# Second batch's projections placed around the first scores, maxima turned inside a part, two FFN rows turned early, last biases one step later

### What does this kernel compute?

```python
x = x + attention(layernorm(x))   # 32 heads of 16, ALiBi bias, causal softmax, projections with bias
x = x + moe(layernorm(x))         # 3 experts (tanh, gelu, silu), 2 per batch, gates from the first token
x = x + mlp(layernorm(x))         # silu gate of 1376, the smaller half by size set to 0, times up, down
x = x + moe(layernorm(x))         # the same weights again
```

### What does the change do?

For the first batch's scores: parts 0 and 1 of the second batch now come before all eight groups, part 2 after them, then the turning of the maxima, and part 3 after that; VectorE does residues 0 and 1 before the maxima and residues 2 and 3 after them, and VectorE rather than ScalarE copies the second batch's turned rows. In the later batches the maxima are turned between the two halves of part 3. ScalarE copies the maxima ahead of part 3 and sends the first of the three row blocks itself. FFN 1 turns rows 0 and 1 during the last attention, into banks 5 and 4, with their copies and low halves there; GpSimd takes the low part of the first second-layer weight, VectorE mixes row 0 before the last residual additions, and one logit comes later. In both FFNs the biases of the last row are added after the low halves of the last row are taken, ahead of the last sum, and not a step before.

```diff
--- before.py
+++ after.py
@@ -473,7 +473,7 @@
 
 
         HT_BANK, Y_BANK, AT_BANK = 6, 7, (4, 5)
-        FIRST_HT_BANK = 5
+        FIRST_HT_BANKS = (5, 4)
         PROD_BANK = (6, 7, 6)
         CHECK_BANK = 7
         gate_ps = ps[:, 0:3, :].rearrange("p b n -> p (b n)")[:, 0:I]
@@ -498,6 +498,9 @@
                 eng.dma_start(stack[t:TROWS:len(TERMS), hs, :],
                               cuts[side, half, term[side]].rearrange("(d h) t -> d h t", d=HD)
                               ).then_inc(scat[half].sem, 16)
+
+        def send_maximum(eng, m):
+            eng.dma_start(qst[SROWS + m:SROWS + m + 1, :, :], nmaxT[m * H:(m + 1) * H, :]).then_inc(nm_in.sem, 16)
 
         def row_banks(b):
             return first_rows if b == 0 else work
@@ -551,9 +554,8 @@
 
             def send_maxima(b):
                 need(sp, nmT_ok, b, 1)
-                for m in range(MAX_PARTS):
-                    sp.dma_start(qst[SROWS + m:SROWS + m + 1, :, :],
-                                 nmaxT[m * H:(m + 1) * H, :]).then_inc(nm_in.sem, 16)
+                for m in range(1, MAX_PARTS):
+                    send_maximum(sp, m)
 
             def load_experts(w_in, raw, here, es):
                 for e in es:
@@ -708,6 +710,7 @@
             scale_route(norm2, route1, 0)
             for t in range((B - 2) * TB, T):
                 norm_rstd(norm2, t)
+            weight_low(w2_first, w2_high, w2_low, 0, 0)
             scale_route(norm2, route1, 1)
 
             def mlp_low(n):
@@ -756,6 +759,8 @@
                 need(act, nmT_ps, b, 1)
                 nc.scalar.copy(nmaxT[0:MAX_PARTS * H, :],
                                maxima_bank[0:MAX_PARTS * H, 0:S]).then_inc(nmT_ok.sem, 1)
+                need(act, nmT_ok, b, 1)
+                send_maximum(act, 0)
 
             def first_part(b, f):
                 side, pair = f % 2, f // 2
@@ -801,7 +806,8 @@
                 if b == B - 1:
                     for n in range(2):
                         normal_row(norm2, n, ffn1.row)
-                    ffn_turned(ffn1, 0, FIRST_HT_BANK)
+                    for n in range(2):
+                        ffn_turned(ffn1, n, FIRST_HT_BANKS[n])
                 if b >= 1:
                     magnitudes(norm2, route1, (b - 1) * TB + 1)
 
@@ -858,7 +864,6 @@
             second_part(0, 3)
             need(act, cuts_out[0], 0, 16 * 2)
             send_rows(act, 0, 0, 1)
-            turned_rows(1)
             need(act, cuts_out[1], 0, 16 * 2)
             send_rows(act, 0, 1, 1)
             for b in range(B - 1):
@@ -875,15 +880,10 @@
                 first_part(b + 1, 1)
                 second_part(b + 1, 1)
                 first_part(b + 1, 2)
-                if b == 0:
-                    second_part(1, 2)
+                maxima(b)
+                second_part(b + 1, 2)
                 first_part(b + 1, 3)
-                if b == 0:
-                    second_part(1, 3)
-                maxima(b)
-                if b >= 1:
-                    second_part(b + 1, 2)
-                    second_part(b + 1, 3)
+                second_part(b + 1, 3)
                 attend(b)
             turned_heads(B - 2)
             need(act, v_out, B - 1, TB)
@@ -900,7 +900,7 @@
                             need(act, ffn.aT_ps, n - 2, s + 1)
                             nc.scalar.copy(aT_hi[:, s, :, :], ps[:, AT_BANK[s], :].rearrange("p (c t) -> p c t", c=KC)
                                            ).then_inc(ffn.aT.sem, 1)
-                    if n < T:
+                    if n < T and (n > 1 or ffn is ffn2):
                         ffn_turned(ffn, n, HT_BANK)
                     if n <= T:
                         functions(ffn, n - 1, 1)
@@ -1019,6 +1019,11 @@
                 for j in range(TB):
                     nc.vector.tensor_scalar(h_sb[:, j, :], x_sb[:, b * TB + j, :], moments[:, j, 0:1],
                                             rstd[:, j:j + 1], ALU.subtract, ALU.mult).then_inc(h_ok.sem, 1)
+
+            def turned_rows_high(b, j):
+                need(dve, hT_ps, b, j + 1)
+                nc.vector.tensor_copy(rowsT_hi[:, :, j * P:(j + 1) * P],
+                                      row_banks(b)[j].rearrange("p (c t) -> p c t", c=KC)).then_inc(hT_ok.sem, 1)
 
             def turned_rows_low(b, j):
                 need(dve, hT_ok, b, j + 1)
@@ -1190,17 +1195,12 @@
             for j in range(TB):
                 value(0, j)
             for j in range(TB):
+                turned_rows_high(1, j)
+            for j in range(TB):
                 turned_rows_low(1, j)
             residue(1, 0)
+            residue(1, 1)
             dve.wait_ge(ranks_set, 3 * E)
-
-            def early(g):
-                if g == 0:
-                    residue(1, 1)
-                elif g == 2:
-                    residue(1, 2)
-                elif g == 4:
-                    residue(1, 3)
 
             def steady(b, g):
                 if g == 0:
@@ -1221,10 +1221,10 @@
                     residue(b + 1, 1)
 
             for b in range(B - 1):
-                maxima(b, early if b == 0 else lambda g: steady(b, g))
+                maxima(b, lambda g: steady(b, g) if b >= 1 else None)
+                residue(b + 1, 2)
+                residue(b + 1, 3)
                 if b >= 1:
-                    residue(b + 1, 2)
-                    residue(b + 1, 3)
                     for j in range(TB):
                         x_plus(b - 1, j)
                 attend(b)
@@ -1374,10 +1374,11 @@
                 if e < TB:
                     x_plus(B - 2, e)
             attend(B - 1)
-            ffn_low(ffn1, 0, FIRST_HT_BANK)
+            for n in range(2):
+                ffn_low(ffn1, n, FIRST_HT_BANKS[n])
             for j in range(TB):
                 turned_heads_low(B - 1, j)
-            for e in range(2, 2 + E + 1):
+            for e in range(2, 2 + E):
                 logit_row(route1, (B - 2) * TB + e // E, e % E)
 
             def mix(ffn, route, n, s):
@@ -1451,9 +1452,9 @@
                     if n >= T:
                         ending(n)
                     if n >= 2:
+                        if n == T + 1:
+                            second_bias(ffn, route, T - 1)
                         finish(ffn, route, n - 2, after)
-                    if n == T:
-                        second_bias(ffn, route, T - 1)
                     if n == 3:
                         router.scores()
                         router.ranks()
@@ -1473,12 +1474,14 @@
                     nc.vector.tensor_tensor(wg_lo[:, c], wg_raw[:, c], wg_hi[:, c].bitcast(F32),
                                             ALU.subtract).then_inc(wg_low, 1)
 
+            mix(ffn1, route1, 0, 0)
             for j in range(TB):
                 x_plus(B - 1, j)
                 need(dve, x_add, B - 1, j + 1)
                 norm_stats(norm2, (B - 1) * TB + j)
-                weight_low(w2_first, w2_high, w2_low, 0, j)
-            mix(ffn1, route1, 0, 0)
+                if j == 0:
+                    weight_low(w2_first, w2_high, w2_low, 0, 1)
+            logit_row(route1, (B - 2) * TB + 1, 2)
             ffn_dve(ffn1, route1, norm3, lambda: weight_low(w2_first, w2_high, w2_low, 0, 2), gate_low)
 
             def search(n):
@@ -1661,7 +1664,7 @@
                                                 start=(i == 0 and c == 0), stop=(i == 2 and c == KC - 1))
                 last.then_inc(v_ps.sem, 1)
 
-            def turned_part(b, f):
+            def turned_part(b, f, between=None):
 
                 side, pair = f % 2, f // 2
                 if b >= 1 and f >= 2:
@@ -1669,6 +1672,8 @@
                 elif b >= 1:
                     need(pe, hT_low, b, f + 1)
                 for m in range(2):
+                    if m == 1 and between is not None:
+                        between()
                     columns = slice((2 * pair + m) * P, (2 * pair + m + 1) * P)
                     for i, (rows_there, weight_there, rows, weight) in enumerate(projections):
                         need(pe, rows_there, b, TB)
@@ -1859,7 +1864,8 @@
                     if n < T:
                         if n == 3:
                             need(pe, route.groups[1].taken, 0, 1)
-                        ffn_turn(ffn, n, HT_BANK)
+                        if n > 1 or ffn is ffn2:
+                            ffn_turn(ffn, n, HT_BANK)
                     if n == T + 1:
                         ending()
                     if n >= 2:
@@ -1891,7 +1897,8 @@
                     if g >= 2:
                         back(b, g - 2)
                     if g == NG and b == B - 1:
-                        ffn_turn(ffn1, 0, FIRST_HT_BANK)
+                        for n in range(2):
+                            ffn_turn(ffn1, n, FIRST_HT_BANKS[n])
 
             pe.wait_ge(ident_ok, 4)
             turn_rows(0)
@@ -1900,20 +1907,15 @@
             for j in range(TB):
                 value(0, j)
             turn_rows(1)
```

(18 more changed lines are left out.)

### Where does the old version spend its time?

One profiled execution on the slowest core, in us unless ns is written; L12 is line 12 of the kernel. 1 busy time (PEld: TensorE's weight loads), 2 busy tenths in 40 slices (PEclk: granted clock), 3 DMA queues, 4 the chain that ended last, 5 costly groups with the idle time before them and its releaser, 6 DMA issues.

```text
span 713.0 us, 10154 instructions
## 1 busy us (share of the span) xinstructions
PE 658.1 (92%) x3784; PEld 486.1 (68%) x3784; DVE 476.4 (67%) x905; ACT 343.3 (48%) x536; POOL 84.7 (12%) x185
## 2 busy tenths in 40 slices
PE   5895999999998889999989999999999999999997
PEld 4783678678676567887776665756757555787875
DVE  6555495696589769787694655274463797868555
ACT  5221734613634663442357996485582924435221
POOL 4411002102100020100133000100100120100000
PEclk9987999999999999999999999999999999999999
DMA  8494423321744240000143000000001304000000
GB/s 269 123 276 123 116 63 89 94 90 56 236 124 151 106 151 9 0 1 1 25 169 126 0 1 0 1 0 1 0 1 42 136 0 177 2 29 16 16 30 30
DMA packets 31763, 51.35 MB, mean 72 GB/s; under 512 B 3433, under 2 KB 17132, under 8 KB 30159
## 3 DMA queue, kind: packets, MB, share of 16 engines
q1 hardware_dynamic: 31330, 49.12, 21.4%
q10 hardware_dynamic: 384, 1.57, 1.0%
HBM read 42.09 MB, written 8.40 MB: 71 GB/s over the span
## 4 chain that ended last, share of the span: by engine, by line
PE 76%; DVE 13%; ACT 4%; DMA 2%; issue 2%; POOL 1%; SPq 1%; ACTq 1%; DVEq 0%; POOLq 0%
PE ps L1815 12%; PE ps L1848 11%; PE ps L2040 11%; PE ps L1979 10%; PE ps L1678 6%; PE ps L1983 5%; PE ps L1756 2%; DVE nmax L1072 2%; PE ps L1746 2%; PE ps L1660 2%; PE ps L1824 2%; PE ps L1694 2%; DVE prodT L1587 1%; ACT sign_junk L966 1%; DVE x_sb L1416 1%
## 5 line engine op out<-in xcount | busy, mean ns | idle before, releaser
L2040 PE MATMUL ps<-wdT,prodT 128*128 128x512 f32 (+1 forms) x176 | 77.7, 597 | 0.4
L795 ACT ACTIVATE probsT<-ps 128x1536 f32<-128x1536 f32 x32 | 46.2, 1450 | 38.2 <-PE ps L1746 38.0
L2040 PEld LDWEIGHTS ps<-wdT,prodT 128*128 128x128 f32 (+1 forms) x176 | 32.8, 190 | 40.7 <-issue 38.3
L834 ACT ACTIVATE funs<-ps 128x512 f32<-128x512 f32 x16 | 9.6, 598 | 91.8 <-PE ps L1817 80.9
L667 POOL TENSOR_SCALAR ln_spread<-ln_moments 128x1 f32<-128x1 f32 x24 | 8.5, 354 | 298.4 <-DVE ln_moments L1143 298.3
L1149 DVE SCALAR_TENSOR_TENSOR junk<-x_sb,gate_row 128x512 f32<-128x512 f32 x48 | 41.2, 859 | 1.0
L1587 DVE COPY prodT<-ps 128x512 f32<-128x512 f32 (+1 forms) x24 | 13.7, 599 | 40.4 <-PE ps L2029 40.0
L1072 DVE TENSOR_REDUCE nmax<-ps 128x4 f32<-128x1024 f32 x32 | 38.8, 1213 | 0.0
L1416 DVE SCALAR_TENSOR_TENSOR x_sb<-b_row,coef,x_sb 128x512 f32<-128x512 f32 x48 | 36.2, 754 | 1.8
L901 ACT CAST aT_hi<-ps 128x512 fp32r<-128x512 f32 x32 | 17.2, 590 | 38.1 <-PE ps L1824 38.1
L966 ACT ACTIVATE sign_junk<-mlp_size_next,minus_guess 128x1376 bf16<-128x1376 f32 x24 | 34.6, 1443 | 0.8
(11 more groups left out here) (280 smaller groups left out, 1720.5 us busy)
## 6 DMA issues: line engine op xcount, KB each, us to landing
cuts<-parts SPq DMA_DIRECT2D x16, 384.0 KB, 3.2
qst<-cuts SPq DMA_DIRECT2D x48, 128.0 KB, 2.7
w_first_raw<-in_L_ffn_w SPq DMA_DIRECT2D x6, 1024.0 KB, 8.0
w_second_raw<-in_L_ffn_w SPq DMA_DIRECT2D x6, 1024.0 KB, 8.6
kst<-cuts SPq DMA_DIRECT2D x36, 128.0 KB, 2.6
wqkv_raw<-in_L_attn_a_w_attn SPq DMA_DIRECT2D x3, 1024.0 KB, 8.2
wdT<-in_L_attn_b_w_down SPq DMA_DIRECT2D x1, 2560.0 KB, 10.0
wg_raw<-in_L_attn_b_w_gate SPq DMA_DIRECT2D x1, 2048.0 KB, 8.1
```

What stands on the lines that cost most here:

```text
L795: nc.scalar.activation(probsT[:, g % 2, :].rearrange("p (k n) -> p k n", k=3), slot[g % 2], ACT.Exp).then_inc(exp_ok.sem, 1)
L2040: last = nc.tensor.matmul(ps[:, Y_BANK, :], prodT[0:m, c, :], wdT[0:m, c, :], start=(c == 0), stop=(c == IC - 1))
```

### How fast was the old version?

| what | before |
| --- | --- |
| time, median of 3 | 714.89 us (714.68 to 716.71) |
| profiled execution: time / span | 714.72 / 713.0 us |
| TensorE busy | 658.1 us (92%) |
| VectorE busy | 476.4 us (67%) |
| ScalarE busy | 343.3 us (48%) |
| GpSimd busy | 84.7 us (12%) |
| TensorE's share of the chain that ended last | 76% |

### Did it help?

The kernel now needs 1.6% less time.

| what | before | after |
| --- | --- | --- |
| time, median | 715.8 us (714.68 to 717.26) | 704.15 us (703.38 to 705.04) |
| ratio | | 0.9836, 95% interval 0.9816 to 0.9856 |
| span of the profiled execution | 713.0 us | 703.3 us |

What follows compares the result with a forecast made beforehand. The prediction took TensorE to bound the kernel and summed 7 + 2.9 + 1.5 + 2.3 = 13.7 us of gains, of which it took 12.4, forecasting 702.5 us, between 698.5 and 707.

Steps and rivals of the forecast that it cites:

- The first batch: First batch's scores and maxima: uninterrupted maxima, ScalarE's sending and a steadier clock, less a wait, gain 7 us in sum.
- The clock that no longer falls: First batch, 56 to 68 us: TensorE's granted clock, 0.73 there before, no longer falls; about 1.5 us gained.
- the wait for the first exponential: First batch: the first exponential waits for the fourth part's copy, a loss of 0.7 us.
- The maxima: First batch: VectorE's maxima run from about 43.3 to 57.2 us, ending 5.7 us earlier.
- ScalarE's sending of one row block: First batch, transfer of the maxima: ScalarE sends one row block, saving some 0.5 us.
- The later maxima: Later batches: turning the maxima half a part earlier removes the two middle transfer waits, last loses 0.5 us; 2.9 us.
- The last batch: Last batch: its wait for the maxima's transfer, some 1.2 us, loses 0.5 us.
- The start of FFN 1: FFN start: TensorE's 3.4 us wait for row 1's low half goes, the next wait takes over; only 1.5 us gained.
- The ends of the FFNs: Both FFN ends: moving the last row's biases returns about 2.3 us of the 2.9 us waits for `aT_lo`.
- The rival: First attention: VectorE-paced scores idle TensorE a third of the time, its clock stays down; 717 us, slower given 0.02.
- flat discount: Whole kernel: of the summed 13.7 us only 12.4 is taken, as some gain will meet later waits.

### Why was the prediction right, and where it was wrong?

The main cause of the measured gain is the first batch's stage. Before, VectorE's eight groups of maxima, 13.9 us of work, took 19.3 us, because three residues stood among them and waited for TensorE's parts, and all of attention waits for the last maximum. With TensorE's parts and VectorE's residues on either side of the maxima, the last maximum ended 4.6 us earlier, and TensorE met the first turned scores at full clock and not near half (1.00 where it was 0.53). The first attention ended 5.7 us earlier by the trace, more than any other stretch gained. With this order alone the kernel took 710.4 us beside 718.5, a ratio of 0.989 (0.985 to 0.993).

Both halves of that order are needed. With only VectorE's residues moved the ratio was 0.9988 (0.9974 to 1.0001): VectorE then waited for scores that stood behind the parts. TensorE's order cannot come alone, as VectorE would then wait for a part that TensorE makes behind scores that wait for VectorE. With the whole change, but the rows copied late by ScalarE, the first maximum came 3.2 us later and the kernel took 707.0 us instead of 704.15.

Point by point:

- The first batch was forecast at 7 us and brought 5.7 (6.3 to 6.7 in three other traces with the new order). The mechanism was the forecast one, maxima that run without a break. The clock that no longer falls, less the wait for the first exponential, was forecast at 0.8 us and brought 1.1: from the first turned scores to the first weighted sum it took 2.9 us instead of 4.0, with a wait of 0.56 in it. Two terms were too large. The maxima were forecast to end at 57.2 us and ended at 58.3 (at 57.6 with this order alone): in the changed kernel's profiled run the clock fell among the scores (0.57 granted from 47 to 50.5 us). ScalarE's sending of one row block was forecast at 0.5 us and brought nothing: issued earlier, the blocks landed more slowly (2.8 us and mostly 2.75 for the last two, where it had been 2.15), and the last one 3.34 us after the first issue, where it had been 3.36.
- The later maxima were forecast at 2.9 us and brought 3.2: 1.6 us in each of the two middle batches, where TensorE now turns them at 110.77 us with half a part left to hide the transfer. No run had this alone, but the two stretches lasted 54.2 and 53.9 us in all four traces with it and 55.75 and 55.5 in all four without it. The last batch, forecast at 0.5, brought nothing; it had only ScalarE's sending.
- The start of FFN 1 was forecast to gain 1.5 us and lost 4.5 (38.8 to 43.4 us). This is the step that failed. The forecast saw rightly that the next wait, for the low part that the first product of an expert's second layer (back product) needs, would take over. It did not see that giving GpSimd a weight's low part slows VectorE, on whose list that wait depends. GpSimd worked for 8.03 us, and in it VectorE's logits took 1.88 and 1.78 us instead of 0.85, a weight's low part 3.36 instead of 2.29, a mix 1.86 instead of 0.75. TensorE waited 6.7 us, its clock fell to half, and its next sixteen matmuls took 6.5 us. With that low part back on VectorE the stretch took 39.8 us; with GpSimd's part cut to 16 of 512 columns and VectorE's list unchanged, 39.6. So some 3.7 us of the 4.5 are GpSimd's doing. Whether the other 0.9 us is a loss at all is not shown: with its code as before, this stretch took 38.8 to 40.4 us in four traces. But the forecast gain of 1.5 us did not come either. With VectorE at its usual lengths TensorE still waits 3.6 us for `aT_lo`, as long as it had waited for row 1's low half, and the granted clock from 264 to 271 us is 0.59. VectorE works there without a pause, behind its wait for ScalarE's copies of the weights' high parts, and this bounds the stretch. With GpSimd's part cut, VectorE stood 4.39 us for such a copy, where it stood 2.59 with the whole low part on its own list; so 2.29 us less of work brought `aT_lo` forward by 0.3 us only.
- The ends of the FFNs were forecast at 2.3 us and brought 5.0 (3.7 and 1.3). The mechanism was right, the first term too small. It counted the wait of 1.9 us for the last low half but not what followed it: the granted clock was 0.77 from 365 to 372 us before, with eight matmuls of 2.86 us that take 1.98 at full clock, and eight transposes of 1.91 that take 1.03. With the biases alone moved this stretch became the same 3.7 us shorter.
- The rival, a clock that falls under scores paced by VectorE and stays down, did not come. In the changed kernel's trace the clock fell among the scores but was back at 1.00 from 56 us on; in the four other traces with the new order it was 1.00 from 42 to 68 us.

That the total was near is partly luck, because two errors met: 4.5 us lost where 1.5 were forecast as won, and 2.7 us more at the ends of the FFNs. The sum of 13.7 us had been cut to 12.4 by a flat discount; the spans say 9.7 and the medians 11.65, and this spread between executions is as large as some of the terms.

On VectorE and GpSimd, the Trainium skill ("SBUF — State Buffer", section "Who interferes with whom") says that a VectorE instruction with two inputs in SBUF contends with a GpSimd instruction that reads SBUF, and that the port pair which the two share is an exclusive lock. The trace agrees: the slowed ones, logit, low part and mix, each read two tensors from SBUF, and each lost about 1.0 us (1.88 against 0.85, 3.36 against 2.29), near the 1.27 us that each of GpSimd's four instructions for FFN 2's weight takes, nearly all beside VectorE instructions that read one tensor or none from SBUF. GpSimd lost as well: its instruction beside VectorE's low part of 3.36 us took 3.31 us. By that rule of the Trainium skill the move to GpSimd was a loss to be expected: VectorE's saving of one low part of 2.29 us is less than four delays of 1 us.

### What carries over to other kernels?

Where a chain of one engine's short steps ends a stage, take everything out of its queue that waits for another engine, and move that engine's work as well: VectorE's order alone brought the last maximum forward by 0.3 us, both orders by 4.6. Before giving work to GpSimd to relieve VectorE, count what VectorE does beside it, since here 8 us of GpSimd's work cost VectorE 4.1 us where it was to save 2.3. Count too what VectorE would then wait for: with GpSimd's work cut to almost nothing, the 2.3 us saved brought the awaited result forward by 0.3. Price a removed wait on TensorE with the clock that falls after it: a wait of 1.9 us was worth 3.7.

### What did the runs show that was not expected?

- A low part of 128 x 2048 on GpSimd took 8.03 us beside a busy VectorE; the same work for FFN 2, in four pieces of 1.27 us, took 4.97, with no VectorE instruction beside it that reads two tensors from SBUF but for its last 0.3 us. Both engines lose where they meet.
- Cut to 16 of 512 columns, GpSimd's four pieces still took 3.86 us, but that is not the price of small pieces. The shortest took 0.22 us, and the longest, 2.26 us, lay beside VectorE's low part of 2.30 us (shortest, median and longest in ns):

```profile
L695 POOL TENSOR_TENSOR w_first_lo<-w_first_raw,w_first_hi x4: 219/746/2262, 258.5 to 261.5; 128x16 fp32r<-128x16 f32 x4
```

- Of three transfers of 16 KB, two issued at once by SyncE and ScalarE and one 0.6 us later by SyncE, the last landed no sooner (3.34 us behind the first issue) than when SyncE issued all three one after another (3.36).
- At the end of FFN 1 the moved biases took 3.24 us beside GpSimd, where three of them take 2.3 without it; TensorE did not wait for them, and the stretch became 3.7 us shorter all the same.
